# Streaming a matrix through slots of half a block in place of whole blocks: a row-normalised product with layer norm

## The edit

The 17 slots of 128 x 2048 become 34 of 128 x 1024. Each half of a block has its own slot, its own DMA of 512 KB, its own wait at each engine and its own release; the copies in HBM are laid out so that a half is contiguous for each partition. The pieces whose sums ScalarE takes are cut anew, into 1024 columns of one row (two of 512 where a row's length isn't a multiple of 1024), so the 92 flat blocks give some 184 sums in place of 124. The order of the steps, the number of split halves and the bytes are the same. The initial zeroing of `flat_sum` is gone, and with it ScalarE's wait for it.

```diff
-SLOTS = 17
+SLOTS = 34
...
-EPI_SLOTS = 5
+EPI_SLOTS = 10
...
-WIDE_SLOTS = 2
+WIDE_SLOTS = 4
+AFTER_PRODUCT = 2
...
-        self.slot = self.round = None
-        self.after_sum = self.after_flat = self.after_product = None
+        self.slot, self.round, self.before = [None, None], [None, None], [None, None]
+
+    def done(self, h):
+
+        return 2 * (self.flat_no if self.flat else self.m) + h + 1
...
         def freed(s):
-            return self.release[last[s]] if last[s] else 0
+            if last[s] is None:
+                return 0
+            b, h = last[s]
+            return self.release[b] + h / 2 + (0 if b.flat else AFTER_PRODUCT)
...
-            s = min(free, key=freed)
-            assert freed(s) < self.at[b]
...
+            for h in range(2):
+                s = min(free, key=freed)
+                assert last[s] is None or self.release[last[s][0]] < self.at[b]
+                rounds[s] += 1
+                b.slot[h], b.round[h], b.before[h] = s, rounds[s], last[s]
+                last[s] = (b, h)
...
-def flat_parts(j, n):
-
-    run, parts = n * W, []
-    lo, end = j * K * W, (j + 1) * K * W
-    while lo < end:
-        k = lo // run
-        hi = min((k + 1) * run, end)
-        parts.append((k, lo // (K * W) - k * run // (K * W), lo - j * K * W, hi - j * K * W))
-        lo = hi
-    return parts
+def flat_parts(i, n):
+
+    full = n // 2
+    if i < K * full:
+        return [(i // full, i % full, 0, HALF)]
+    i -= K * full
+    return [(2 * i, full, 0, W), (2 * i + 1, full, W, HALF)]
...
-            slots = [early.enter_context(nc.sbuf_tensor(f"slot{s}", [P, K * W], F32)) for s in range(SLOTS)]
-        slots_r = [sb(f"slot_r{s}", [P, K * W], F32R) for s in range(SLOTS)]
+            slots = [early.enter_context(nc.sbuf_tensor(f"slot{s}", [P, HALF], F32)) for s in range(SLOTS)]
+        slots_r = [sb(f"slot_r{s}", [P, HALF], F32R) for s in range(SLOTS)]
...
+        def wait_load(eng, b, h):
+            eng.wait_ge(slot_loaded[b.slot[h]], 16 * b.round[h])
+
+        def slot_free(eng, before):
+
+            b, h = before
+            eng.wait_ge(flat_summed if b.flat else multiplied, b.done(h))
...
             def load(b):
-                if b.after_sum is not None:
-                    sp.wait_ge(summed, b.after_sum)
-                if b.after_flat is not None:
-                    sp.wait_ge(flat_summed, b.after_flat)
-                if b.after_product is not None:
-                    sp.wait_ge(multiplied, b.after_product)
-                sp.dma_start(slots[b.slot][:, :], adj_block(b)).then_inc(slot_loaded[b.slot], 16)
+                for h in range(2):
+                    if b.before[h]:
+                        slot_free(sp, b.before[h])
+                    sp.dma_start(slots[b.slot[h]][:, :], adj_half(b, h)).then_inc(slot_loaded[b.slot[h]], 16)
...
                 for k in plain:
                     done += 1
-                    mm = pe.matmul(bank(x), y[:, p, k * D:(k + 1) * D], slots[b.slot][:, k * W:(k + 1) * W],
+                    if k % 2 == 0:
+                        wait_load(pe, b, k // 2)
+                    mm = pe.matmul(bank(x), y[:, p, k * D:(k + 1) * D], rows_k(b, k),
...
             def split_hi(b):
                 for h, n in b.halves:
-                    wait_load(act, b)
+                    wait_load(act, b, h)
...
             def flat_sums(b):
-                wait_load(act, b)
-                for k, j, lo, hi_ in flat_parts(b.piece, flat_of[b.r]):
-                    part_of = slots[b.slot][:, lo:hi_]
-                    ins = nc.scalar.activation(part_of, part_of, ACT.Copy, accum_out=flat_sum[:, b.r, k, j:j + 1])
-                ins.then_inc(flat_summed, 1)
+                if b.piece == 0 and b.r >= 2:
+                    act.wait_ge(folded, b.r - 1)
+                for h in range(2):
+                    wait_load(act, b, h)
+                    for k, j, lo, end in flat_parts(2 * b.piece + h, flat_of[b.r]):
+                        part_of = slots[b.slot[h]][:, lo:end]
+                        ins = nc.scalar.activation(part_of, part_of, ACT.Copy,
+                                                   accum_out=flat_sum[:, b.r % 2, k, j:j + 1])
+                    ins.then_inc(flat_summed, 1)
...
-            act.wait_ge(pool_set, 1)
```

More of the change, by code:

```diff
@@ L239, in hi_buf @@
     def hi_buf(self, n):
-        return n % HI_BUFS if n < self.wide_half else (n - self.wide_half) % (HI_BUFS + 2 * WIDE_SLOTS)
+        return n % HI_BUFS if n < self.wide_half else (n - self.wide_half) % (HI_BUFS + WIDE_SLOTS)
     def bank_free(self, x):
@@ L257, in freed, with take @@
         def freed(s):
-            return self.release[last[s]] if last[s] else 0
+            if last[s] is None:
+                return 0
+            b, h = last[s]
+            return self.release[b] + h / 2 + (0 if b.flat else AFTER_PRODUCT)
+        def take(count):
+            slots = sorted(free, key=freed)[:count]
+            free.difference_update(slots)
+            return slots, [last[s] for s in slots]
         for b in self.loads:
             if self.epi is None and b in late and b.sum_no is None:
-                self.epi = sorted(free, key=freed)[:EPI_SLOTS]
-                self.epi_before = [last[s] for s in self.epi]
-                free -= set(self.epi)
+                self.epi, self.epi_before = take(EPI_SLOTS)
             if self.wide is None and b in wide:
-                self.wide = sorted(free, key=freed)[:WIDE_SLOTS]
-                self.wide_before = [last[s] for s in self.wide]
-                free -= set(self.wide)
-            s = min(free, key=freed)
-            assert freed(s) < self.at[b]
[L271 to L280, removed]
-def flat_parts(j, n):
-    run, parts = n * W, []
-    lo, end = j * K * W, (j + 1) * K * W
-    while lo < end:
-        k = lo // run
-        hi = min((k + 1) * run, end)
-        parts.append((k, lo // (K * W) - k * run // (K * W), lo - j * K * W, hi - j * K * W))
-        lo = hi
-    return parts
+                self.wide, self.wide_before = take(WIDE_SLOTS)
+            for h in range(2):
[10 more added lines that the diff above has]
+    return [(2 * i, full, 0, W), (2 * i + 1, full, W, HALF)]
 def gnn_resnorm(nc, x, adj, flat, lam, out):
@@ L301, in gnn_resnorm @@
     flat_from = {r: sum(flat_of[q] for q in range(r)) for r in flat_of}
-    PARTS = max((p[1] + 1 for r, n in flat_of.items() for j in range(n) for p in flat_parts(j, n)), default=1)
+    PARTS = max((n + 1) // 2 for n in flat_of.values())
     held_sums = {st.t + 1: len(st.sums) for st in plan.steps}
@@ L309, in gnn_resnorm @@
     first_resident = NP - RESIDENT
-    adj_rows = adj.rearrange("c r p f -> (c r p) f")
+    adj_rows = adj.rearrange("c r h p f -> (c r h p) f")
     x_rows = x.rearrange("(r p k) d -> (r p) (k d)", p=P, k=K)
@@ L339, in gnn_resnorm @@
         rs = sb("rs", [P, 5, K])
-        flat_sum = sb("flat_sum", [P, NP, K, PARTS])
+        flat_sum = sb("flat_sum", [P, 2, K, PARTS])
         flat_all = sb("flat_all", [P, K])
@@ L390, in gnn_resnorm, with adj_half, rows_k @@
         stored = sem("stored")
-        def adj_block(b):
+        def adj_half(b, h):
             if b.flat:
-                return flat[flat_from[b.r] + b.piece]
-            return adj_rows[(b.c * NP + b.r) * P:(b.c * NP + b.r + 1) * P, :]
+                return flat[2 * (flat_from[b.r] + b.piece) + h]
+            at = 2 * (b.c * NP + b.r) + h
+            return adj_rows[at * P:(at + 1) * P, :]
+        def rows_k(b, k):
+            return slots[b.slot[k // 2]][:, k % 2 * W:(k % 2 + 1) * W]
         def bank(x):
@@ L403, in hi_part @@
             j = plan.hi_buf(n)
[L404 to L407, removed]
+            part_of = hi[:, j, :] if j < HI_BUFS else slots_r[plan.wide[j - HI_BUFS]][:, :]
+            return part_of if dtype == F32R else part_of.bitcast(F32)
         def panel(r):
@@ L412, in panel @@
             j = r - first_resident
-            return slots[plan.epi[K]][:, j * W:(j + 1) * W]
+            return slots[plan.epi[NP // 2 + j // 2]][:, j % 2 * W:(j % 2 + 1) * W]
         def turned(e):
             return row_ps[:, :] if e % 2 else prod[:, (BANKS - 1) * 512:BANKS * 512]
[L418 to L428, removed]
+        def wait_load(eng, b, h):
[3 more added lines that the diff above has]
+            eng.wait_ge(flat_summed if b.flat else multiplied, b.done(h))
         def own_x(e):
-            return slots[plan.epi[e // K]][:, e % K * W:(e % K + 1) * W]
+            return slots[plan.epi[e // 2]][:, e % 2 * W:(e % 2 + 1) * W]
         def by_k(ap):
@@ L445, in load @@
             def load(b):
-                if b.after_sum is not None:
-                    sp.wait_ge(summed, b.after_sum)
-                if b.after_flat is not None:
-                    sp.wait_ge(flat_summed, b.after_flat)
-                if b.after_product is not None:
-                    sp.wait_ge(multiplied, b.after_product)
```

(58 more changed lines are left out.)

## The computation

```python
lambda_max = 1.0 + relu(lambda_)
alpha = (2.0 * lambda_max - 2.0) / lambda_max
beta = 2.0 / lambda_max
Ak = alpha * I + beta * adj            # here I is the identity, 8192 x 8192
row_sum = Ak.sum(axis=1)
d = power(row_sum, -0.5)               # 0 where it is infinite
A = d[:, None] * Ak * d[None, :]
out = layernorm(x + A @ x, axis=-1, eps=1e-5)
```

## Baseline

| | before |
|---|---|
| time, median of 3 runs | 977.34 us (975.83 to 978.46) |
| the profiled execution's own time | 975.75 us |
| its span in the profile | 973.9 us |
| PE (TensorE) busy | 834.2 us, 86% |
| DVE (VectorE) busy | 625.8 us, 64% |
| ACT (ScalarE) busy | 491.2 us, 50% |
| DMA, bytes and mean rate | 378.05 MB, 388 GB/s |

### Its profile

One profiled execution on the slowest core, in us unless ns is written; L12 is line 12 of the kernel. 1 busy time (PEld: TensorE's weight loads), 2 busy tenths in 40 slices (PEclk: granted clock), 3 DMA queues, 4 the chain that ended last, 5 costly groups with the idle time before them and its releaser, 6 DMA issues.

```text
span 973.9 us, 8512 instructions
## 1 busy us (share of the span) xinstructions
PE 834.2 (86%) x2720; PEld 500.0 (51%) x2720; DVE 625.8 (64%) x903; ACT 491.2 (50%) x589; POOL 130.6 (13%) x124
## 2 busy tenths in 40 slices
PE   0087797797898989989898999899999988999996
PEld 0032332342343444545565666566766655777774
DVE  0321511522424445777888797978888889899996
ACT  6444043052140523537473646368696645598882
POOL 3000000000000100000000000000011129254333
PEclk9999999999999999999999999999999999999998
DMA  8999999999999999999999999999999998788692
GB/s 360 421 419 421 421 417 421 419 420 421 419 420 420 419 420 420 419 420 420 419 414 365 378 401 357 390 345 422 419 384 419 412 411 346 292 348 334 265 383 110
DMA packets 57211, 378.05 MB, mean 388 GB/s; under 512 B 6480, under 2 KB 6480, under 8 KB 12624
## 3 DMA queue, kind: packets, MB, share of 16 engines
q1 hardware_dynamic: 57168, 377.51, 95.3%
HBM read 373.29 MB, written 4.19 MB: 388 GB/s over the span
## 4 chain that ended last, share of the span: by engine, by line
PE 40%; DMA 32%; DVE 16%; issue 6%; ACT 4%; SPq 1%; POOL 1%; ACTq 0%; DVEq 0%; POOLq 0%
DMA slot<-adj_dram 24%; PE prod L494 11%; DVE slot_r L587 8%; DMA slot<-flat_dram 7%; PE resident L494 7%; PE prod L507 5%; PE prod L511 5%; PE prod L509 5%; ACT slot L791 2%; PE resident L507 2%; DVE part L580 2%; PE resident L511 2%; PE resident L509 2%; ACT hi L784 1%; DVE part L581 1%
## 5 line engine op out<-in xcount | busy, mean ns | idle before, releaser
L494 PE MATMUL prod<-slot,y 128*128 128x512 f32 x704 | 323.8, 602 | 36.0 <-DMA slot<-adj_dram 29.2
L791 ACT ACTIVATE slot<-slot 128x2048 f32<-128x2048 f32 (+3 forms) x124 | 181.4, 1463 | 239.9 <-DMA slot<-flat_dram 239.9
L587 DVE TENSOR_TENSOR slot_r<-slot,hi 128x1024 fp32r<-128x1024 f32 x204 | 251.6, 1258 | 72.0 <-ACT hi L784 71.4
L784 ACT ACTIVATE hi<-slot 128x1024 fp32r<-128x1024 f32 x204 | 210.0, 1053 | 167.6 <-DMA slot<-adj_dram 112.5
L494 PEld LDWEIGHTS prod<-slot,y 128*128 128x128 f32 x704 | 132.6, 192 | 190.7 <-issue 182.0
L595 DVE TENSOR_TENSOR acc<-acc,prod 128x512 f32<-128x512 f32 x163 | 110.4, 681 | 120.7 <-PE prod L494 117.1
L509 PE MATMUL prod<-slot_r,y_hi 128*128 128x512 f32 x416 | 163.9, 394 | 0.0
L507 PE MATMUL prod<-hi,y_hi 128*128 128x512 f32 x306 | 143.0, 467 | 11.5 <-DVE slot_r L587 11.3
L494 PE MATMUL resident<-slot,y 128*128 128x512 f32 x256 | 117.5, 597 | 15.0 <-DMA slot<-adj_dram 15.0
L511 PE MATMUL prod<-hi,y_lo 128*128 128x512 f32 x306 | 119.7, 391 | 0.0
L509 PEld LDWEIGHTS prod<-slot_r,y_hi 128*128 128x128 f32 x416 | 78.3, 188 | 26.9 <-issue 13.4
(11 more groups left out here) (72 smaller groups left out, 648.1 us busy)
## 6 DMA issues: line engine op xcount, KB each, us to landing
slot<-adj_dram SPq DMA_DIRECT2D x256, 1024.0 KB, 14.1
slot<-flat_dram SPq DMA_DIRECT2D x92, 1024.0 KB, 15.7
xin<-x_dram SPq DMA_DIRECT2D x16, 256.0 KB, 10.4
slot<-x_dram SPq DMA_DIRECT2D x16, 256.0 KB, 9.2
out_dram<-slot SPq DMA_DIRECT2D x16, 256.0 KB, 5.3
lam_sb<-lam_dram SPq DMA_DIRECT2D x1, 0.5 KB, 2.8
```

The lines of the kernel that those rows point to most:

```text
L494: mm = pe.matmul(bank(x), y[:, p, k * D:(k + 1) * D], slots[b.slot][:, k * W:(k + 1) * W], start=(begins and done == 1), stop=(last and do ...
L587: nc.vector.tensor_tensor(slots_r[b.slot][:, cols], slots[b.slot][:, cols], hi_part(n, F32), ALU.subtract).then_inc(lo_ready, 1)
L784: nc.scalar.activation(hi_part(n), slots[b.slot][:, h * HALF:(h + 1) * HALF], ACT.Copy).then_inc(hi_ready, 1)
L791: ins = nc.scalar.activation(part_of, part_of, ACT.Copy, accum_out=flat_sum[:, b.r, k, j:j + 1])
```

## Expected

The prediction took the DMA queue to bound the first half, and queue, TensorE and VectorE all to be nearly full after 500 us. 977 + 36 + 3 - 14 gave about 1002 us, set to 1000, range 972 to 1014.

## Timing with the edit

Run time went up by 1.2%.

| | before | after |
|---|---|---|
| time, median of 4 runs each | 977.36 us (975.83 to 978.46) | 988.38 us (988.00 to 990.21) |
| the profiled execution's own time | 975.75 us | 990.21 us |
| its span | 973.9 us | 987.8 us |
| mean DMA rate over the span | 388 GB/s | 383 GB/s |

The kernel became slower by 1.2%: the ratio is 1.0118, with a 95% interval from 1.0099 to 1.0136, or +11 us in the medians. The two profiled executions lie 14 us apart, the one of before near the low end of its times and the one of after at the high end, so the traces account for a few microseconds more than the medians.

The account below looks back on a forecast made before the run.

Parts of the forecast that it names:

- the first half waits for loads, and passes their cost on in full: Up to 520 us the DMA queue stays full and everything waits for loads, so all +36 us is on the path.
- a smaller load costs 0.18 us more of queue time: Full queue up to 520 us: half a block takes 1.34 us, a block 2.67 us; 203 x 0.18 = +36 us.
- the forecast's own rule: DMA cost as a fixed part per DMA plus a part per byte; rates of 421 and 346 GB/s gave 0.18 us fixed.
- 0 to 6 us more are lost in the second half: After 520 us, 145 blocks want 387 us plus 24 us for x; no queue room at 393 GB/s: 0 to 6 us.
- a third to a half of TensorE's 35 idle us comes back: After 500 us, slots free by halves let ScalarE, VectorE and TensorE start half a block earlier: gain 12 to 16 us.
- The way to "not slower" that was named: Queue keeps 420 GB/s with 4 KB rows, leaving only the 12 us gain: 965 us; chances 0.17 faster, 0.06 same.

## Looking back

### Why the direction was right and the size was not

**The cause.** The kernel is slower because the queue moves rows of 4 KB more slowly than rows of 8 KB. With rows of 4 KB (and the halves of a block apart in HBM, which was not tried alone) as the only difference, one DMA for each whole block and whole slots as before, the kernel took 988.5 us where the one with half slots took 988.4 and the one before 977.1 to 977.4. The rate of the full queue is 409 GB/s in place of 420, a block costs 2.564 us in place of 2.497, and 203 blocks lie on the path of the first 520 us: 13.6 us, near the 14 us by which the traces differ. The Trainium skill agrees: its page "DMA: Bandwidth & Descriptors", section "iDMA fabric — 4 AXI ports for 8 engines, asymmetric across TPBs", gives 408.7 GB/s for one core's load stream with 1 MiB to a DMA and rows of 4 KiB, and here it was 409.

**The range.** That the time fell into the stated range of 972 to 1014 us is in part luck. The forecast added 36 us for slower loads and 3 for the second half, and took off 14 us for slots that come free by halves; the traces show about 14, 0 and 0. The loss was put 22 us too high and the gain 14 us too high, and the two errors work against each other: with the loss as forecast and no gain the sum is 1016 us, outside the range.

**That the first half waits for loads, and passes their cost on in full: right.** The queue was full up to 520 us before and up to 540 us after, and what it lost there stood at the end: VectorE's write of the scaled `x`, once in each step, came 13.4 us late in the step at 533.7 us and 14.0 us late in the last, at 795.6 us.

**That a smaller load costs 0.18 us more of queue time, 36 us up to 520 us: the step that failed.** The forecast read the window from 938 to 950 us as loads of `x` with rows of 2 KB, since its share was 1.00 and its rate 346 GB/s. Those loads lie elsewhere. SyncE's timeline of before (start us, us, engine, line, what):

```profile
770.39 8.82 SPq L456 DMA_DIRECT2D slot<-x_dram  x16
```

```profile
901.48 39.17 SPq L452 DMA_DIRECT2D slot<-adj_dram  x13
940.69 31.12 SPq L475 DMA_DIRECT2D out_dram<-slot  x16
```

From 940.69 us on SyncE issues the stores of the results, each of which waits for its normalisation, and the last loads of `adj` run out. Cut into pieces the window shows a dip to 246 GB/s at a share of 0.83, beside 403 at 1.04. In the trace's records of single rows, the first of the two pieces below holds rows of 8 KB alone, of the last loads, and the second almost only the stores' rows of 2 KB. So 346 GB/s is a mean over two kinds of work and a pause.

```profile
942.00:944.00 2.00, 2.00 (x10) 1.63 (x9) 2.00 (x3) 1.66 (x2) 2.00 (x2) 1.00 0.83 246
...
946.00:948.00 2.00, 2.00 (x10) 1.64 (x9) 2.00 (x3) 2.00 (x5) 0.00 (x0) 1.00 1.04 403
```

The stretch that does hold loads of `x` behind one another is 778 to 786 us:

```profile
778.00:786.00 8.00, 8.00 (x29) 5.10 (x28) 7.96 (x11) 3.29 (x4) 2.07 (x1) 1.00 1.06 388
```

By the records it holds almost only rows of 2 KB. It gives 388 GB/s, so 0.676 us for 256 KB against 0.624 us at 420. By the forecast's own rule (a fixed part and a part per byte) that is 0.07 us more for a block in two loads, 2.565 us, and 203 x 0.07 = 14 us. The measured 409 GB/s is what this row would have forecast. The rule named the wrong owner as well, a cost of each DMA: two DMAs of 512 KB and one of 1 MiB, both with rows of 4 KB, ran at the same 409 GB/s and took 988.8 and 988.5 us. The Trainium skill's page "DMA: Bandwidth & Descriptors", section "Rules for kernel authors", asks for 1 MiB or more to a DMA for the highest bandwidth. With a queue that is always full, 512 KB lost nothing here beside 1 MiB with the same rows.

**That 0 to 6 us more are lost in the second half, because the queue has no room left: not so.** The last 444 us hold the same busy times as before to within 1 us on TensorE and VectorE; the queue's share only rose from 0.97 to 0.99, and from 0.80 to 0.83.

**That a third to a half of TensorE's 35 idle us comes back, 12 to 16 us: it did not.** With the new transfers put into the old whole slots the kernel took 988.8 us, so the finer slots are worth 0.4 us in all, less than the runs scatter. So no gain lies hidden behind the slower loads; whether the finer grain gives a little and costs as much itself was not tried apart. The estimate took a share of all idle time without asking what ends it. TensorE's own waits in the second half of before, and of after, where the lines have moved by a few numbers (engine, line, what waited <- for what: us, times, longest us):

```profile
PE prod L507 <- DVE slot_r L587: 12.3, 16, 1.3
PE resident L507 <- DVE slot_r L587: 10.2, 10, 3.6
```

```profile
PE prod L502 <- DVE slot_r L585: 12.3, 17, 1.6
PE resident L502 <- DVE slot_r L585: 6.6, 9, 1.9
```

These waits, 22.5 us before and 18.9 after, are most of what TensorE waits there. They end with VectorE's splits, not with a load. One step further up, ScalarE's waits for loads and for its buffers are as long as they were:

```profile
ACT hi L784 <- PE prod L511: 32.7, 42, 3.4
ACT hi L784 <- DMA slot<-adj_dram: 30.9, 22, 3.9
...
DVE slot_r L587 <- ACT hi L784: 27.2, 15, 4.0
```

```profile
ACT hi L782 <- PE prod L506: 34.5, 44, 3.0
...
ACT hi L782 <- DMA slot<-adj_dram: 28.6, 22, 4.1
DVE slot_r L585 <- ACT hi L782: 27.4, 16, 4.7
```

That these waits don't react to loads at all would be too much: with 16 whole slots in place of 17 the kernel took 984.0 us, 6.9 us more, and ScalarE's waits for loads nearly doubled in the second half:

```profile
ACT hi L784 <- DMA slot<-adj_dram: 58.3, 32, 3.9
```

Room counts, but a half that goes free early is little room. An estimate from the trace of before: a half that TensorE multiplies in f32 takes 1.72 us in the chain that ended last, and a block passes each 3.1 us in the last 444 us (145 blocks), so half a slot goes free 1.72 us earlier out of 3.1, 0.28 of a block on average; at 6.9 us a block that is 2 us, and 12 us would have taken nearly two blocks. Why not even 2 us are seen was not tried.

**The way to "not slower" that was named** (a queue that keeps 420 GB/s with rows of 4 KB) did not come: 409 GB/s from the first full fortieth on.

### What to carry to other kernels

A change of a tile's shape changes the rows of its DMAs: where a queue is full on the path, cost it by its rows, with a rate read from the same kernel. Before a window stands for a kind of transfer, look in the queue's timeline at what was issued there and cut the window finer; a full share and a low rate can be a mixture. And before idle time is counted as a gain, read what ended it: a buffer that goes free sooner shortens only the waits that such a buffer ends.

### What the runs showed of the hardware

- A row of a load costs a fixed time beside its bytes. At 420, 409 and 388 GB/s over 16 DMA engines one row of 8, 4 and 2 KB takes an engine 312, 160 and 84 ns, which fits about 8 ns for each row and 38 ns for each KB. The traces' records of single rows agree, with medians of 313, 162 to 164 and 86 ns. With the queue full and rows of 4 KB, it made no difference whether a DMA held 1 MiB or 512 KB.
- A load to 64 partitions is far slower than one to 128: two loads of 512 KB, to partitions 0 to 63 and 64 to 127 with rows of 8 KB, moved 221 GB/s from 12 to 480 us where one load to 128 partitions moved 420, with the queue's share full in both, and the kernel took 1490.8 us. One row of 8 KB took 624 ns there in the median in place of 313. Later in the same run the rate was higher, 299 GB/s from 544 to 784 us, and why is not known. The Trainium skill's page "DMA: Bandwidth & Descriptors", section "The descriptor swizzle", says that in a transfer to 128 partitions half of the engines write the ports of partitions 0 to 63 and the other half those of 64 to 127; a load to 64 partitions would then have half of the ports, and the rate of the first 480 us is near half, though no run looked at the ports.
- A full share says nothing of the rate: the share of the DMA engines was 1.01 to 1.06 at 221, 388, 409 and 420 GB/s alike.
